# Second FFN product with the weights stationary and 512 nodes streaming, its result turned back by DMA and VectorE

## What was changed

The second product now takes 128 columns of the weights as the stationary side and streams 512 nodes, six matmuls in place of twelve. Its result stands with features on partitions. ScalarE copies it to SBUF (`ffn_out`), SyncE stores it to HBM and loads it back in four quarters, VectorE turns 32x32 blocks (`turn_u`) and adds the residual, now with both inputs in SBUF. The back end is spread over two steps, and its parts move in the order of VectorE, GpSimd and SyncE; the residual has three buffers, and the earlier edge stage keeps 14 loads in flight in place of 18.

```diff
-SB = 18
+SB = 14
+RS = 3
@@ SyncE
-            def quarters(n, tile, rows_n, stored_n, landed, turned, to):
-                wait_count(sp, landed, 64 * (n - 1))
-                sp.dma_start(rows_n[n % 2].rearrange("(t p) d -> p t d", p=P), tile).then_inc(stored_n, 16)
+            def keep(n, rows_n, tile, stored_n, landed):
+                wait_count(sp, landed, 16 * QS * (n - 1))
+                sp.dma_start(rows_n, tile).then_inc(stored_n, 16)
+            def spread(n, parts_of, to, stored_n, landed, turned):
                 sp.wait_ge(stored_n, 16 * (n + 1))
                 wait_count(sp, turned, n)
                 for q in range(QS):
-                    sp.dma_start(to[SQ * q:SQ * q + SQ, :, :], rows_n[n % 2].rearrange("(j n) (q e) -> q n j e", n=SQ, q=QS)[q]).then_inc(landed, 16)
+                    sp.dma_start(to[SQ * q:SQ * q + SQ], parts_of[q]).then_inc(landed, 16)
...
+                if o.exists(NG):
+                    sp.wait_ge(u_copied, KC * (o.n + 1))
+                    keep(o.n, u_rows[o.par].rearrange("(k p) n -> p k n", p=P), u_t, u_stored, u_quarters)
                 if norm: (z is stored)
+                if o.exists(NG):
+                    spread(o.n, u_rows[o.par].rearrange("(c f) (a m) -> a f c m", f=SQ, a=QS), uq, u_stored, u_quarters, u_turned)
                 if norm: (z is loaded back)
@@ GpSimd, nodes
-                if o.exists(NG):
-                    second_rstd(o)
                 if g.exists(NG):
                     gather_records(g)
                 if n.n >= 1 and n.exists(NG):
                     z_rest(n)
+                if o.exists(NG):
+                    second_rstd(o)
@@ ScalarE
+            def ffn_out(o):
+                act.wait_ge(act_used, MF * o.n + MF)
+                wait_count(act, u_stored, 16 * o.n)
+                for k in range(KC):
+                    act.copy(by_quarters(u_t[:, k, :]), by_tiles(acc(o)[:, k, :])).then_inc(u_copied, 1)
...
+                    if m == 2 and o.exists(NG):
+                        ffn_out(o)
                     if m == 2 and norm:
                         first_norm(n)
@@ VectorE
+            def turn_u(o):
+                dve.wait_ge(u_quarters, 16 * QS * (o.n + 1))
+                wait_count(dve, out_ready, o.n)
+                dve.transpose(u.rearrange("p t (c f) -> p c t f", f=SQ), uq).then_inc(u_turned, 1)
             def add_ffn(o):
-                dve.wait_ge(act_used, MF * o.n + MF)
+                dve.wait_ge(u_turned, o.n + 1)
                 dve.wait_ge(res_ready, o.n + 1)
-                for k in range(2):
-                    dve.tensor_tensor(u[:, 2 * k:2 * k + 2, :], acc(o)[:, k, :].rearrange("p (t d) -> p t d", t=2),
-                                      res[:, o.par, 2 * k:2 * k + 2, :], ALU.add).then_inc(u_ready, 1)
+                dve.tensor_tensor(u, u, res[:, o.n % RS], ALU.add).then_inc(u_ready, 2)
...
                     act_rest(i, 1)
-                    add_ffn(o)
+                    finish(i - 2)
                     act_rest(i, 2)
                     turn_input(a)
                     act_rest(i, 3)
-                    second_stats(o)
                     act_rest(i, 4)
-                    centre(o)
+                    turn_u(o)
+                    add_ffn(o)
                     act_rest(i, 5)
                     turn_z(n)
-                    finish(o)
+                    second_stats(o)
                     act_rest(i, 6)
                     lift_add(a)
+                    centre(o)
                     act_rest(i, 7)
@@ TensorE, ffn2_piece
-                for t in range(TG):
-                    if m == 0 and t % 2 == 0:
-                        wait_count(pe, u_ready, 2 * i.n - 3 + t // 2)
-                    cols = slice(t * P, (t + 1) * P)
-                    to = acc(i)[:, t // 2, (t % 2) * D:(t % 2 + 1) * D]
-                    pe.matmul(to, act_hi[:, m % AB, cols], ffn2[0][:, m, :], start=(m == 0 and t % 2 == 0), stop=False, skip_group_check=True)
-                    pe.matmul(to, act_hi[:, m % AB, cols], ffn2[1][:, m, :], start=False, stop=False, skip_group_check=True)
-                    ins = pe.matmul(to, act_lo[:, m % AB, cols], ffn2[0][:, m, :], start=False, stop=(m == MF - 1), skip_group_check=True)
+                for c in range(KC):
+                    if m == 0:
+                        wait_count(pe, u_copied, KC * (i.n - 2) + c + 1)
+                    cols = slice(c * P, (c + 1) * P)
+                    pe.matmul(acc(i)[:, c, :], ffn2[0][:, m, cols], act_hi[:, m % AB, :], start=(m == 0), stop=False)
+                    pe.matmul(acc(i)[:, c, :], ffn2[1][:, m, cols], act_hi[:, m % AB, :], start=False, stop=False)
+                    ins = pe.matmul(acc(i)[:, c, :], ffn2[0][:, m, cols], act_lo[:, m % AB, :], start=False, stop=(m == MF - 1))
```

More of the change, by code:

```diff
@@ L146, in build @@
     h_rows = [nc.dram_tensor(f"h_rows_{i}", (GR, D), F32, kind="Internal").ap() for i in range(2)]
+    u_rows = [nc.dram_tensor(f"u_rows_{i}", (D, GR), F32, kind="Internal").ap() for i in range(2)]
     z_rows = [nc.dram_tensor(f"z_rows_{i}", (GR, D), F32, kind="Internal").ap() for i in range(2)]
@@ L278, in build @@
         y, z = part([TG, D]), part([TG, D])
-        res = part([2, TG, D])
+        res = part([RS, TG, D])
         u = part([TG, D])
@@ L287, in build @@
         h_t, z_t = part([KC, GR]), part([KC, GR])
+        u_t, uq = part([KC, GR]), part([D // SQ, P])
         def pb(name):
@@ L304, in build @@
          x_res_ready, res_part, res_ready, f_done, act_hi_ready, act_f_ready, act_lo_ready, act_used,
-         h_stored, z_stored, h_quarters, z_quarters, h_turned, z_turned,
+         h_stored, z_stored, h_quarters, z_quarters, h_turned, z_turned, u_copied, u_stored, u_quarters, u_turned,
          u_ready, u_stats, u_prepared, u_scaled, out_step, out_ready) = (sem(n) for n in """
@@ L316, in build @@
          x_res_ready res_part res_ready f_done act_hi_ready act_f_ready act_lo_ready act_used
-         h_stored z_stored h_quarters z_quarters h_turned z_turned
+         h_stored z_stored h_quarters z_quarters h_turned z_turned u_copied u_stored u_quarters u_turned
          u_ready u_stats u_prepared u_scaled out_step out_ready""".split())
@@ L355, in by_half, with by_tiles, by_quarters @@
             return a.rearrange("p (b q f) -> p q b f", q=QS, b=KC)
+        def by_tiles(a):
+            return a.rearrange("p (t a n) -> p t a n", a=QS, n=SQ)
+        def by_quarters(a):
+            return a.rearrange("p (a t n) -> p t a n", a=QS, n=SQ)
         def acc(i):
@@ L555, in quarters @@
                 for q in range(QS):
-                    sp.dma_start(to[SQ * q:SQ * q + SQ, :, :], rows_n[n % 2].rearrange("(j n) (q e) -> q n j e", n=SQ, q=QS)[q]).then_inc(landed, 16)
+                    sp.dma_start(to[SQ * q:SQ * q + SQ], parts_of[q]).then_inc(landed, 16)
             def nodes(i):
-                g, o, n, b = i + 4, i - 1, i + 1, i + 3
+                g, o, n, b, p = i + 4, i - 1, i + 1, i + 3, i - 2
+                norm = n.exists(NG) and n.n >= 1
                 if g.exists(NG) and g.n >= NB:
@@ L561, in nodes @@
                     load_nodes(g)
-                if n.exists(NG) and n.n >= 1:
+                if o.exists(NG):
+                    sp.wait_ge(u_copied, KC * (o.n + 1))
+                    keep(o.n, u_rows[o.par].rearrange("(k p) n -> p k n", p=P), u_t, u_stored, u_quarters)
+                if norm:
                     sp.wait_ge(z_ready, n.n + 1)
-                    quarters(n.n - 1, z, z_rows, z_stored, z_quarters, z_turned, zq)
+                    keep(n.n - 1, z_rows[n.par].rearrange("(t p) d -> p t d", p=P), z, z_stored, z_quarters)
@@ new lines, in nodes @@
+                if o.exists(NG):
+                    spread(o.n, u_rows[o.par].rearrange("(c f) (a m) -> a f c m", f=SQ, a=QS), uq, u_stored, u_quarters, u_turned)
+                if norm:
+                    spread(n.n - 1, z_rows[n.par].rearrange("(j n) (q e) -> q n j e", n=SQ, q=QS), zq, z_stored, z_quarters, z_turned)
+                if p.exists(NG):
+                    sp.wait_ge(out_ready, p.n + 1)
+                    sp.dma_start(out_tiles[:, bass.ds(TG * p.n, TG), :], ob[:, p.par, :, :]).then_inc(stored[p.par], 16)
@@ L565, in nodes @@
                 if b.exists(NG):
                     sp.wait_ge(nh_ready, TG * b.n + TG)
-                    quarters(b.n - 2, h[:, b.par, :, :], h_rows, h_stored, h_quarters, h_turned, hq)
-                if o.exists(NG):
-                    sp.wait_ge(out_ready, o.n + 1)
-                    sp.dma_start(out_tiles[:, bass.ds(TG * o.n, TG), :], ob[:, o.par, :, :]).then_inc(stored[o.par], 16)
+                    keep(b.n - 2, h_rows[b.par].rearrange("(t p) d -> p t d", p=P), h[:, b.par, :, :], h_stored, h_quarters)
@@ L571, in _ @@
+                    spread(b.n - 2, h_rows[b.par].rearrange("(j n) (q e) -> q n j e", n=SQ, q=QS), hq, h_stored, h_quarters, h_turned)
             records_stored(sp)
```

(45 more changed lines are left out.)

## What the kernel has to compute

```python
h = _layernorm(out + x, ln1_g, ln1_b)
ff = jax.nn.gelu(h @ ffn_W1.T + ffn_b1, approximate=False) @ ffn_W2.T + ffn_b2   # 256 -> 1024 -> 256
return _layernorm(h + ff, ln2_g, ln2_b)
...
x = x + layer(relu(layernorm(x)), ...)
```

## Where the time went without the edit

| what | value |
|---|---|
| device time, median of 3 runs | 2987.74 us (2985.71 to 2990.1) |
| the profiled execution, its span | 2989.62 us, 2987.9 us |
| TensorE busy over the span | 2797.6 us (94%) |
| chain that ended last | TensorE 83%, of it the first product 37%, the second 36% |
| one step of the pipeline (first product of a piece to the same one a step later) | 25.34 us (1510.54 to 1535.88) |
| busy from 1476 to 1584 us: TensorE, VectorE, ScalarE, GpSimd | 108.0, 85.8, 67.6, 84.0 of 108 us |
| DMA share, bytes in that stretch | 0.56, 146 GB/s |
| ScalarE copy of 128x1024 (cast) | 1.05 us |
| VectorE, operation on 256 columns with two SBUF inputs, four of them | 1.66 us |
| last second product ends, span ends | about 2976 us, 2987.9 us |

### Profiler output for the unedited kernel

One profiled execution on the slowest core, in us unless ns is written; L12 is line 12 of the kernel. 1 busy time (PEld: TensorE's weight loads), 2 busy tenths in 40 slices (PEclk: granted clock), 3 DMA queues, 4 the chain that ended last, 5 costly groups with the idle time before them and its releaser, 6 DMA issues.

```text
span 2987.9 us, 55295 instructions
## 1 busy us (share of the span) xinstructions
PE 2797.6 (94%) x18421; PEld 2537.3 (85%) x18421; DVE 2301.2 (77%) x6041; ACT 1800.1 (60%) x3180; POOL 2209.0 (74%) x1690
## 2 busy tenths in 40 slices
PE   4777475999999999999999999999999999999998
PEld 4677364999999999999999999999999999999997
DVE  5878774777777777777787777778777777777776
ACT  4677363666666666666666666666666666666664
POOL 6777655777777777777777777777777777777773
PEclk9999797999999999999999999999999999999999
DMA  7675584555555555555555555555555555555551
GB/s 152 129 146 139 120 261 110 138 147 146 144 146 147 149 149 149 145 146 148 143 148 149 149 145 139 146 146 145 147 143 145 147 148 149 149 146 145 148 131 54
DMA packets 596944, 431.05 MB, mean 144 GB/s; under 512 B 430505, under 2 KB 533455, under 8 KB 596660
## 3 DMA queue, kind: packets, MB, share of 16 engines
q1 hardware_dynamic: 563771, 348.29, 40.4%
q0 software_dynamic: 31664, 78.07, 15.4%
q10 hardware_dynamic: 1225, 1.15, 0.1%
HBM read 248.04 MB, written 179.39 MB: 143 GB/s over the span
## 4 chain that ended last, share of the span: by engine, by line
PE 83%; POOL 1%; DVE 0%; issue 0%; ACT 0%; DMA 0%; DVEq 0%; POOLq 0%
PE ps_f L1451 37%; PE ps_x L1488 9%; PE ps_t L1466 6%; PE ps_a L1466 6%; PE ps_t L1468 6%; PE ps_a L1468 6%; PE ps_t L1467 6%; PE ps_a L1467 6%; POOL arena L679 0%; ACT arena L846 0%; DMA arena<-sums,node_rows 0%; POOL arena L704 0%; POOL arena L697 0%; POOL arena L685 0%; POOL arena L709 0%
## 5 line engine op out<-in xcount | busy, mean ns | idle before, releaser
L826 ACT ACTIVATE act_hi<-ps_f,hidden_bias 128x512 fp32r<-128x512 f32 x784 | 536.9, 685 | 931.5 <-PE ps_f L1451 931.5
L1311 DVE TENSOR_TENSOR act_lo<-ps_f,act_hi 128x512 fp32r<-128x512 f32 x784 | 539.3, 688 | 477.8 <-ACT ps_f L827 475.5
L1451 PE MATMUL ps_f<-zt_hi,ffn_hi 128*128 128x512 f32 x1568 | 618.8, 395 | 7.9 <-DVE act_lo L1311 6.4
L1451 PE MATMUL ps_f<-zt_hi,ffn_lo 128*128 128x512 f32 x1568 | 620.7, 396 | 0.0
L1451 PE MATMUL ps_f<-zt_lo,ffn_hi 128*128 128x512 f32 x1568 | 618.4, 394 | 0.0
L827 ACT ACTIVATE ps_f<-ps_f,hidden_bias 128x512 f32<-128x512 f32 x784 | 510.3, 651 | 0.0
L679 POOL DMA_INDIRECT arena<-sums,node_rows x392 | 405.6, 1035 | 117.0 <-issue 88.5
L1466 PE MATMUL ps_a<-ffn_hi,act_hi 128*128 128x256 f32 x1568 | 440.2, 281 | 0.0
L1466 PE MATMUL ps_t<-ffn_hi,act_hi 128*128 128x256 f32 x1568 | 439.9, 281 | 0.0
L1468 PE MATMUL ps_a<-ffn_hi,act_lo 128*128 128x256 f32 x1568 | 439.5, 280 | 0.0
L1468 PE MATMUL ps_t<-ffn_hi,act_lo 128*128 128x256 f32 x1568 | 439.2, 280 | 0.0
(11 more groups left out here) (243 smaller groups left out, 6543.9 us busy)
## 6 DMA issues: line engine op xcount, KB each, us to landing
xb<-in_x SPq DMA_DIRECT2D x98, 512.0 KB, 5.1
out<-arena SPq DMA_DIRECT2D x98, 512.0 KB, 4.4
z_rows<-arena SPq DMA_DIRECT2D x97, 512.0 KB, 2.9
arena<-z_rows SPq DMA_DIRECT2D x388, 128.0 KB, 2.8
h_rows<-h SPq DMA_DIRECT2D x96, 512.0 KB, 3.7
arena<-h_rows SPq DMA_DIRECT2D x384, 128.0 KB, 3.6
msgs<-arena SPq DMA_DIRECT2D x49, 256.0 KB, 3.1
arena<-msgs SPq DMA_DIRECT2D x49, 256.0 KB, 5.9
```

The costliest lines, as they stand in the source:

```text
L826: act.activation(act_hi[:, m % AB, :], ps_f[:, m % 2, :], ACT.Gelu, bias=hidden_bias[:, m:m + 1]).then_inc(act_hi_ready, 1)
L1311: dve.tensor_tensor(act_lo[:, m % AB, :], ps_f[:, m % 2, :], act_hi[:, m % AB, :].bitcast(F32), ALU.subtract).then_inc(act_lo_ready, 1)
L1451: ins = pe.matmul(ps_f[:, m % 2, :], ffn1[a][:, k, m * P:(m + 1) * P], zt[b][:, i.par, k, :], start=(j == 0), stop=(j == 3 * KC - 1))
```

## Timing with the edit

The kernel now needs 8.2% more time.

The changed kernel took 3232.72 us (median of 8, 3230.36 to 3239.32) against 2987.61 us (2985.71 to 2993.34) before: a ratio of 1.0819, 95% interval 1.0807 to 1.0831. It is 245 us slower, where 10 us slower was forecast.

What follows compares the result with a forecast made beforehand. The prediction took TensorE, never idle in the node steps, to set the 25.34 us step by its order alone. It summed 2987.7 - 9.5 + 9.5 + 10 = 2998 us, 8 in 10 between 2980 and 3050.

Steps and rivals of the forecast that it cites:

- The new shape of the second product: FFN steps on TensorE: six matmuls of 512 columns take 1.40 us instead of 1.41, giving back about 9.5 us over 784 pieces.
- The last group's way through HBM: Behind the last matmul: two ScalarE copies, a store, four loads and a block transpose add 9.5 us before the residual add.
- ScalarE's copies and the late loads of u: In the steps: copies delay piece 2's GELU to about 0.4 us before TensorE wants its buffer; no separate loads stall was priced.
- Waits of VectorE for GpSimd: In the steps: VectorE's 4-column operation and centre can wait up to 2.4 us, stalling TensorE about 0.1 us per step, 10 in all.
- VectorE's work, crowded at the end of the step: second_stats, lift_add and centre crowd the step's end, with about 2 us of slack between act_rest of piece 7 and TensorE.

## Looking back

### Why the prediction was right or wrong

The main cause of the loss: the reordered back end puts VectorE's `centre` (subtraction of the mean) and `finish` (last scale and add), whose operations have two SBUF inputs, across GpSimd's 2.4 us residual operations: `finish` across the first one on `res`, `centre` across `input_residual`, the one for the layer's input. One of four then waits for GpSimd's to end (`finish` 3.81 us and `centre` 3.27 us, where both took 1.66), the work behind them comes late, and a step grows from 25.34 to 27.77 us. `finish` was hit in 93 of 98 steps and `centre` in 95. With those GpSimd operations cut to 8 of 256 columns, and all else as in the change, the kernel took 2996.2 us in place of 3232.7; with GpSimd whole and `finish` and `centre` made of one-input operations it took 2995.5.

- **The new shape of the second product gives about 9.5 us.** Right. Put alone into the kernel before, it took 2982.3 us against 2991.8 on the same chip. Six matmuls of 512 columns cost 1.40 us, twelve of 256 cost 1.41, and from its first to its last FFN matmul that kernel took 2476.3 us in place of 2486.3.
- **The last group's way through HBM costs 9.5 us behind the last matmul.** Right, and term by term: 1.1 us for the copies, 2.8 for the store, 4.2 for the loads, 1.3 for the turn, which put the add 9.4 us later; from the last matmul to the end of the span it is 19.4 us in place of 10.4, so 9.0. These two terms cancel, as forecast: the runs without the meetings end 4 us above the kernel before. The rest of that is about 4 us in the steps between the first and the last FFN matmul (2480.5 us with the narrowed residual operations, 2476.3 with the shape alone in the kernel before); most of it lies near the two ends, 1.3 us in the third step and 1.7 in the 97th. Why is open.
- **ScalarE's copies and the late loads of u hold nothing up.** Right. The loads landed in 3.1 us. With GpSimd's residual operations narrowed, and all copies, stores and loads in place, VectorE waited for the loads in 27 steps, but TensorE was busy for 1499.79 of the 1500 us from 1000 to 2500.
- **Waits of VectorE for GpSimd stall TensorE by about 0.1 us a step, 10 us in all.** This is the step that failed. The mechanism was named, with `centre` and VectorE's 4-column operation as those who would wait, and both did wait in nearly every step, but it was priced as an odd near miss. Measured, it is 2.54 us in a typical step (27.77 against 25.23 with the new shape alone), and 241 us from the first FFN matmul to the last (2717.6 against 2476.3 us). Two things were missing in the sum. `finish`, moved behind piece 1, was not checked against GpSimd's first residual operation, which starts 0.95 us behind it. And the meetings were taken as chances of a fixed schedule, while the wait itself moves the schedule: a late `finish` makes the next input's turn late, hence GpSimd's `xt_lo`, gathers, `z_rest` and `input_residual`, and that one then meets `centre`. The range, which ended at 3050, left no room for nearly every step being hit twice.
- **VectorE's work, crowded at the end of the step with some 2 us of slack, was called the danger.** It is the order, and not the amount. With the order changed alone (and with it the three residual buffers and the 14 loads), and neither product nor turn, the kernel took 3212.4 us. With the order kept and 1.23 us of VectorE's work taken out of each step it took 3229.3: `centre` then waited for GpSimd's `z_rest` and for `input_residual` and took 5.16 us. With `finish` moved one piece earlier it was free of waits (1.66 us), but the input statistics behind it came later, GpSimd's row slid by 2.0 us within the step, `centre` took 5.47 us and the add 3.17, and the kernel took 3316.9.

The Trainium skill states a rule for these waits in "SBUF — State Buffer", section "Who interferes with whom": a VectorE instruction with two SBUF inputs contends with a GpSimd instruction that reads SBUF, and one with at most one SBUF input, outside the two-port modes, does not. The traces agree on both: the stretched operation ended 0.3 us behind GpSimd's, and batch statistics of one input ran across GpSimd's `z_rest` and `input_residual` at 1.39 and 1.40 us for four. VectorE's 4-column operation has one SBUF input and waited too, 2.21 us; in which mode it ran no trace shows, so it neither bears the rule out nor speaks against it. The same section says that "Issue order, not op shape, decides who blocks"; the runs here show both sides, as GpSimd's first residual operation took 2.57 us in place of 2.40 where it began during one of `finish`.

### What to carry to other kernels

Before moving an operation of VectorE with two SBUF inputs, lay its new place beside GpSimd's timeline: a GpSimd operation of 2.4 us that reads SBUF there can cost nearly its whole length (2.15 us here), and the order of the two engines is one schedule, not two. Read shortest, median and longest of a line when its mean has doubled: an unchanged median with a longest one five times longer points to a wait for another engine, and the engine whose operation ends just before is the one to check. Where both engines pass work to each other in each step, such a wait can feed itself, so taking work away from one of them may give next to nothing, and clearing one meeting by a move that delays the other engine may make it worse.

### What the runs showed of the hardware

- A VectorE operation of 128x256 with both inputs in SBUF took 0.47 us alone and up to 2.63 us beside a GpSimd operation of 2.4 us in the changed kernel, 3.25 us where it lasted across two GpSimd operations in a row. Batch statistics of the same width, with one SBUF input (0.41 us), were not stretched: 0.43 us at most.
- The wait stood in VectorE's busy time, not in its idle time: 2815 us busy against 2301 with the same number of instructions, and 351 us of the growth are `finish` and `centre`, whose median length did not change.
- A 128x4 operation of VectorE with one SBUF input waited as well: 0.17 us at best, 2.21 us at the median, ending 0.03 us behind GpSimd's `z_rest` (1521.14 and 1521.11 us). It had done so in the kernel before (1.14 us), and with GpSimd's residual operations narrowed its 2.21 us cost nothing.
- With weights stationary, 512 streamed columns took 0.233 us from start to start, in the first product as in the new second one; with nodes stationary, 256 columns took 0.117. The column count set the cost within 1%.
